# Graph layer on one core: scatters counted in half groups, dense turns waiting for half groups

### What does this kernel compute?

```python
x_i, x_j = x[dst], x[src]
key, msg, query = x_i @ Wk + bk, x_j @ Wm + bm, (x_j @ Wq + bq) / sqrt(DH)   # each (E, 4, 32)
scores = sum(query * key, axis=2)
alpha = softmax of scores over the edges of one src, times their number
out = segment_sum(msg * alpha, dst, N)
h = out @ W1 + b1
h = relu((h - mean(h)) * rsqrt(var(h) + eps) * gamma + beta)     # mean, var over the nodes
y = layernorm(x + h @ W2 + b2)
```

### What does the change do?

A group's tiles are scattered from the highest to the lowest, and counted as two parts: tiles 6 to 3 and tiles 2 to 0. The parts go round eight semaphores instead of four. `after(k)` no longer is a hand-made step function of k: it works out how many edges lie above the turn's lowest node (the mean and four standard deviations of the binomial), takes the tile of the lowest of them, and returns its part. `bound`, the highest node that each tile may hold without `late`, is written for each part, with 56 memsets instead of 28. For k = 0 to 8 the old order waited for the groups (in order of scattering) 0, 1, 2, 2, 3, 4, 4, 5, 6; the new one waits for the parts 1, 2, 3, 4, 5, 6, 8, 9, 10, where part q belongs to group q // 2. The last two turns waited for groups 25 and 27; now for parts 50 and 54, the latter being the packed group 27.

```diff
--- before.py
+++ after.py
@@ -57,21 +57,32 @@
 DENSE_TURNS = len(TURNS)
 
 
-FIRST = [0, 1, 4]
+FIRST = [U - 1, U - 2, 2]
 DENSE_SLOTS = {0: 1, 1: 2}
 PICKS = [(g, c, k) for g in DENSE_SLOTS for c in range(DENSE_SLOTS[g]) for k in range(c, U)]
+HALVES = [list(range(U - 1, 2, -1)), list(range(2, -1, -1))]
+PARTS = 2 * GROUPS
+RING = 8
+
+
+def part_tiles(q, together):
+    g = GROUPS - 1 - q // 2
+    if together and g in DENSE_SLOTS:
+        return [] if q % 2 else list(range(DENSE_SLOTS[g]))
+    return HALVES[q % 2]
+
+
+def sent_to(q, together):
+    return 16 * sum(len(part_tiles(b, together)) for b in range(q % RING, q + 1, RING))
 
 
 def after(k):
-    return k - min(k // 3, 4) + (2 if k == DENSE_TURNS - 2 else 3 if k == DENSE_TURNS - 1 else 0)
-
-
-def sent(s, together):
-    return DENSE_SLOTS.get(GROUPS - 1 - s, U) if together else U
-
-
-def sent_to(s, together):
-    return 16 * sum(sent(b, together) for b in range(s % 4, s + 1, 4))
+    share = math.sqrt(TURNS[k][0] / N)
+    edges = E * (1 - share) + 4 * math.sqrt(E * share * (1 - share))
+    lowest = max(0, int((E - edges) // P)) if TURNS[k][0] else 0
+    g, tile = divmod(lowest, U)
+    q = 2 * (GROUPS - 1 - g) + (0 if tile in HALVES[0] else 1)
+    return q - 1 if g in DENSE_SLOTS and q % 2 else q
 
 
 def pieces(k):
@@ -82,8 +93,10 @@
     return sum(len(pieces(i)) for i in range(k))
 
 
-def open_below(g):
-    return min([TURNS[k][0] for k in range(DENSE_TURNS) if after(k) < GROUPS - 1 - g])
+def open_below(q):
+    if GROUPS - 1 - q // 2 in DENSE_SLOTS:
+        q -= q % 2
+    return min([N] + [TURNS[k][0] for k in range(DENSE_TURNS) if after(k) < q])
 
 
 def build(nc, x, src, dst, Wk, bk, Wm, bm, Wq, bq, W1, b1, gamma, beta, W2, b2, y):
@@ -225,7 +238,7 @@
 
         laid = PS[3][:, 0:H * TILES]
         turned_weights = [PS[n][0:96, 0:GW] for n in (0, 1, 3, 1)]
-        first_z = [(PS[0][:, 512:512 + D], 0, 1), (PS[1][:, 0:3 * D], 1, 4), (PS[1][:, 512:512 + 3 * D], 4, U)]
+        first_z = [(PS[0][:, 512:512 + D], U - 1, U), (PS[1][:, 0:3 * D], 3, U - 1), (PS[1][:, 512:512 + 3 * D], 0, 3)]
         cells = [PS[2][:, 0:512], PS[2][:, 512:1024], PS[3][:, 0:512], PS[3][:, 512:1024]]
 
         pace = {n: sem(f"pace_{n}") for n in ("pool", "act", "dve", "pe")}
@@ -280,7 +293,7 @@
         d_done, v_done = sem("d_done"), sem("v_done")
         z_first = sem("z_first")
         e_relu, e_made, z_kept = sem("e_relu"), sem("e_made"), sem("z_kept")
-        e_out = [sem(f"e_out{h}") for h in range(4)]
+        e_out = [sem(f"e_out{h}") for h in range(RING)]
 
         def hold(eng, name, s, value):
             if isinstance(value, int):
@@ -465,23 +478,24 @@
             late = sp.value_load(late_i[0:1, 0:1], min_val=0, max_val=ROWS + 2)
 
             def load_z(s, last, together):
-                for b in range(max(0, last - 3), last + 1):
-                    sp.wait_ge(e_out[b % 4], sent_to(b, together))
+                for b in range(max(0, last - RING + 1), last + 1):
+                    if part_tiles(b, together):
+                        sp.wait_ge(e_out[b % RING], sent_to(b, together))
                 if s >= 4:
                     sp.wait_ge(z_moved, pieces_to(s - 3))
                 sp.dma_start(zin[s % 4][:, 0:TURNS[s][1] * D], turn_nodes(z_d, s)).then_inc(z_in[s % 4], 16)
 
             def work(together):
                 for s in range(DENSE_TURNS):
-                    load_z(s, after(s) if together else GROUPS - 1, together)
+                    load_z(s, after(s) if together else PARTS - 1, together)
                     if 5 <= s + 1 < DENSE_TURNS:
                         load_x(s + 1)
-                for s in range(GROUPS - 4, GROUPS):
-                    sp.wait_ge(e_out[s % 4], sent_to(s, together))
+                for q in range(PARTS - RING, PARTS):
+                    sp.wait_ge(e_out[q % RING], sent_to(q, together))
 
             with sp.If(late > 0):
-                for s in range(GROUPS - 4, GROUPS):
-                    sp.wait_ge(e_out[s % 4], sent_to(s, False))
+                for q in range(PARTS - RING, PARTS):
+                    sp.wait_ge(e_out[q % RING], sent_to(q, False))
                 work(False)
             with sp.Else():
                 work(True)
@@ -522,9 +536,9 @@
                         step(pool.memset(signs[32 * q:32 * q + 32, col:col + 1], -1.0))
                         step.settle()
             pool.sem_inc(consts, 1)
-            for g in range(GROUPS - 1):
-                step(pool.memset(bound[:, g * U:(g + 1) * U], float(open_below(g))))
-            step(pool.memset(bound[:, (GROUPS - 1) * U:TILES], float(N)))
+            for q in range(PARTS):
+                first = (GROUPS - 1 - q // 2) * U + HALVES[q % 2][-1]
+                step(pool.memset(bound[:, first:first + len(HALVES[q % 2])], float(open_below(q))))
             step(pool.memset(zring[:, 0:2, :], 0.0))
             step(pool.iota(seqno, [[1, SORT]], base=0, channel_multiplier=SORT))
             step(pool.iota(col_i[:, :], [[1, SORT]], base=0, channel_multiplier=0))
@@ -636,29 +650,32 @@
 
             pool.wait_ge(zeroed, 16 * CHUNKS)
 
-            def scatter(s, together):
+            def scatter(q, together):
+                s = q // 2
                 g = GROUPS - 1 - s
                 few = together and g in DENSE_SLOTS
-                if few:
-                    pool.wait_ge(z_dense, len(DENSE_SLOTS) - g)
-                elif s:
-                    pool.wait_ge(z_kept, s)
-                if s >= 4:
-                    pool.wait_ge(e_out[s % 4], (s // 4) * 16 * U)
-                for k in range(sent(s, together)):
+                tiles = part_tiles(q, together)
+                if tiles and q >= RING:
+                    pool.wait_ge(e_out[q % RING], sent_to(q - RING, together))
+                if tiles and q % 2 == 0:
+                    if few:
+                        pool.wait_ge(z_dense, len(DENSE_SLOTS) - g)
+                    elif s:
+                        pool.wait_ge(z_kept, s)
+                for k in tiles:
                     if s == 0 and k in FIRST:
                         pool.wait_ge(z_first, FIRST.index(k) + 1)
                     at = column(picked_i, g + k) if few else column(out_i, g * U + k)
                     pool.indirect_dma_start(out=z_d[:, :], out_offset=at, in_=group(big, g)[:, k * D:(k + 1) * D],
                                             in_offset=None, bounds_check=N - 1,
-                                            oob_is_err=False).then_inc(e_out[s % 4], 16)
+                                            oob_is_err=False).then_inc(e_out[q % RING], 16)
 
             with pool.If(late > 0):
-                for s in range(GROUPS):
-                    scatter(s, False)
+                for q in range(PARTS):
+                    scatter(q, False)
             with pool.Else():
-                for s in range(GROUPS):
-                    scatter(s, True)
+                for q in range(PARTS):
+                    scatter(q, True)
 
         @block.scalar
         def _(act):
@@ -769,7 +786,7 @@
                 if s >= 2:
                     act.wait_ge(e_made, s + 1)
                 h = group(big, GROUPS - 1 - s)
-                for a, b in ((0, D), (D, GW)) if s == 0 else ((0, GW),):
+                for a, b in ((GW - D, GW), (0, GW - D)) if s == 0 else ((0, GW),):
                     act.activation(ringA[:, s % 2, a:b], h[:, a:b], ACT.Relu, bias=bn[:, 7:8],
                                    scale=bn[:, 5:6]).then_inc(e_relu, 1)
 
@@ -1051,7 +1068,7 @@
                 step.settle()
                 step(dve.tensor_tensor(ends, ends, bound, ALU.is_ge))
                 step.settle()
-                step(dve.tensor_reduce(counted, ends[:, 0:TILES - U], AX.X, ALU.add))
+                step(dve.tensor_reduce(counted, ends[:, 0:TILES - len(HALVES[0])], AX.X, ALU.add))
                 step.settle()
                 dve.sem_inc(late_pe, 1)
 
@@ -1598,7 +1615,7 @@
                                           ALU.is_equal).then_inc(pick_made, 1)
 
             with dve.If(late > 0):
-                dve.wait_ge(e_out[(GROUPS - 1) % 4], 16 * U * (GROUPS // 4))
+                dve.wait_ge(e_out[(PARTS - 1) % RING], sent_to(PARTS - 1, False))
             for s in range(DENSE_TURNS + 1):
                 dense_turn(s)
             step.settle()
```

### What does the profiler show before the change?

One profiled execution on the slowest core, in us unless ns is written; L12 is line 12 of the kernel. 1 busy time (PEld: TensorE's weight loads), 2 busy tenths in 40 slices (PEclk: granted clock), 3 DMA queues, 4 the chain that ended last, 5 costly groups with the idle time before them and its releaser, 6 DMA issues. The chain is left out here.

```text
span 854.4 us, 8211 instructions
## 1 busy us (share of the span) xinstructions
PE 580.9 (68%) x2105; PEld 339.4 (40%) x2105; DVE 598.1 (70%) x1762; ACT 288.0 (34%) x510; POOL 603.5 (71%) x652
## 2 busy tenths in 40 slices
PE   1556456454676886675999468875788787787983
PEld 1222222232353553342444324433545445454741
DVE  5999999966101011058798698894379999999977
ACT  0121221201111101112100225664446667667545
POOL 7777777776677776776677567554677777777770
PEclk9975555556666557667899888997889998989885
DMA  2444445323111112135500436544389999999964
GB/s 63 163 145 168 139 139 177 130 93 130 43 53 53 52 53 52 46 95 179 218 2 2 114 101 192 178 117 143 124 284 352 397 376 367 372 383 370 365 244 178
DMA packets 47477, 146.38 MB, mean 171 GB/s; under 512 B 16991, under 2 KB 24748, under 8 KB 47420
## 3 DMA queue, kind: packets, MB, share of 16 engines
q1 hardware_dynamic: 21912, 67.74, 23.1%
q10 hardware_dynamic: 7748, 47.81, 14.1%
q0 software_dynamic: 17760, 30.20, 12.3%
HBM read 84.73 MB, written 64.14 MB: 174 GB/s over the span
## 5 line engine op out<-in xcount | busy, mean ns | idle before, releaser
L547 POOL DMA_INDIRECT rows<-in_x,src_i x189 | 191.3, 1012 | 59.3 <-issue 57.0
L652 POOL DMA_INDIRECT z_d<-big,out_i x182 | 178.9, 983 | 65.1 <-issue 54.2
L547 POOL DMA_INDIRECT rows<-in_x,pair_i x126 | 120.5, 957 | 47.7 <-issue 43.3
L1616 PE MATMUL ps<-ident,rows 128*128 128x128 f32 x322 | 67.4, 373 | 93.7 <-DMA rows<-in_x,src_i 52.8
L1616 PEld LDWEIGHTS ps<-ident,rows 128*128 128x128 f32 x322 | 52.3, 191 | 135.3 <-DMA rows<-in_x,src_i 71.7
L799 ACT ACTIVATE room<-room,lnsm 128x128 f32<-128x128 f32 x208 | 82.4, 481 | 2.2 <-DVE lnsm L1581 2.2
L1420 DVE SCALAR_TENSOR_TENSOR ringB<-ps,bkc,zring 128x896 f32<-128x896 f32 x12 | 13.8, 1151 | 82.4 <-PE ps L1612 82.4
L1611 PE MATMUL ps<-ringA,wm 128*128 128x512 f32 x56 | 52.4, 1034 | 23.7 <-ACT ringA L675 21.2
L1548 DVE BATCH_NORM_STATS2 lnst<-room 128x6 f32<-128x128 f32 x322 | 64.6, 278 | 0.8
L1573 DVE TENSOR_TENSOR room<-room,ps 128x512 f32<-128x512 f32 (+1 forms) x92 | 51.3, 611 | 19.4 <-PE ps L1894 19.4
L1881 PE MATMUL ps<-w,ringA 128*128 128x128 f32 x378 | 61.8, 313 | 0.0
(11 more groups left out here) (390 smaller groups left out, 1163.3 us busy)
## 6 DMA issues: line engine op xcount, KB each, us to landing
z_d<-zring ACTq DMA_DIRECT2D x24, 896.0 KB, 3.8
room<-in_x SPq DMA_DIRECT2D x22, 896.0 KB, 6.8
y<-room ACTq DMA_DIRECT2D x22, 896.0 KB, 9.6
rows<-z_d SPq DMA_DIRECT2D x14, 896.0 KB, 8.7
ringB<-z_d SPq DMA_DIRECT2D x7, 896.0 KB
zring<-z_d SPq DMA_DIRECT2D x6, 896.0 KB
room<-last_d SPq DMA_DIRECT2D x21, 224.0 KB, 3.3
zring<-in_x SPq DMA_DIRECT2D x5, 896.0 KB, 7.6
```

The lines of the kernel that those rows point to most:

```text
L547: pool.indirect_dma_start(out=rows[:, slot, k * D:(k + 1) * D], out_offset=None, in_=x[:, :], in_offset=column(table, t + k)).then_inc(don ...
L652: pool.indirect_dma_start(out=z_d[:, :], out_offset=at, in_=group(big, g)[:, k * D:(k + 1) * D], in_offset=None, bounds_check=N - 1, oob_i ...
L1616: last = pe.transpose(out[:, k * P:(k + 1) * P], data[:, k * P:(k + 1) * P], ident[:, :])
```

### How long did it take before?

| | before |
| --- | --- |
| time, median of 3 | 859.2 us (858.9 to 860.29) |
| profiled execution | 856.23 us, span 854.4 us |
| PE busy | 580.9 us (68%) |
| DVE busy | 598.1 us (70%) |
| ACT busy | 288.0 us (34%) |
| POOL busy | 603.5 us (71%) |
| scatters to z_d (L652) | 182, mean 983 ns, about 0.30 us between two |
| DMA share 640 to 700, 700 to 760, 760 to 800 us | 0.98, 1.00, 1.01 |

### Faster or slower?

Faster: a run takes 0.75% less time than it did.

The new kernel takes 853.0 us (median of 7 runs, 851.22 to 855.19), the kernel before 859.2 us (856.64 to 861.86): ratio 0.9925, 95% interval 0.9902 to 0.9947. The new profile's span is 849.4 us, the old one 854.4 us.

What follows compares the result with a forecast made beforehand. VectorE's train of dense turns, 8.28 us each, was taken as the bound, with its early start as the gain and GpSimd's scatters capping the end: 859.2 - 6.6 + 0.4 = 853.0 us, range 850.5 to 857.5.

Steps and rivals of the forecast that it cites:

- VectorE works without waiting from about 633 us on: Dense turns: VectorE's chain repeats every 8.28 us between statistics blocks, so work done there sooner by other engines buys nothing.
- Turns 1 and 2 stop starving: Start of dense turns: earlier loads land before VectorE needs them; 23.15 us becomes 16.56 us, 6.6 us gained.
- the train behind moves forward as a whole: Dense turns after the first two: the whole train starts earlier by the 6.6 us gained at its start.
- two to five half groups shorter: Waits of the turns after turn 2: each waits for two to five half groups of scatters less.
- The scatters set a cap at the last turn: End: scatters keep their pace, leaving 6.7 us of slack at the last turn; 0.4 us taken off as it becomes tight.
- The loss at the packing stays: Packing near 813 us: the turn VectorE starves on keeps its loss, since the packing follows VectorE's own pace.
- The 28 more memsets fall into idle time: Kernel start: 28 more memsets, about 1 us, fall into idle time of GpSimd.
- The rival, full DMA engines eating the gain: 640 to 820 us: earlier loads lengthen each other and scatters' landing, TensorE's clock low at packing; 861 us; slower 0.05.

### Why was the prediction right?

The prediction gave 853.0 us, and 853.0 us was measured. The main cause is that two waits were shortened together: the dense turns start sooner, and the rows of turn 27, the last but one, are asked for sooner. With every turn's wait put back the new kernel took 860.9 us; with only turn 27's wait short 859.3 us; with only turn 27's wait put back 859.2 us; with both parts short (turns 1 to 5 and 27) 854.6 us, and with all short 853.0 us. Neither part alone gives a gain beyond its interval.

The profiles say the same. Measured from the first scatter to the end of the span, the last stage took 263.2 us before, 263.8 us with only turn 27's wait short, 260.7 us with all waits short but that one, and 256.1 us with turns 1 to 5 and 27 short. In all four VectorE lost the same 4 us at the packing (12.03 to 12.15 us between two statistics instead of 8.1), so the 7.1 us do not come from TensorE's clock. That the forecast was met to 0.1 us is luck: the interval of the measured gain is 4.6 to 8.4 us, and one of the steps that the sum rests on failed.

- **VectorE works without waiting from about 633 us on, 8.28 us a turn.** Right. Its statistics stand 8.1 to 8.4 us apart in all kernels where VectorE doesn't starve.
- **Turns 1 and 2 stop starving, worth 23.15 - 16.56 = 6.6 us.** Right. They took 16.1 us, and turn 2 stood 7.1 us earlier from the first scatter. In the new kernel's profile turn 3 then lost 1.2 us (9.48 us instead of 8.28). ScalarE, ahead of turn 1's store, waited for the first store of `y`, which took 11.45 us, and so came late to its work for VectorE:

```profile
622.48 11.45 DMA y<-room
...
634.42 0.31 ACT L808 ACTIVATE lnsm<-lnsm,epsc 128x14 f32<-128x14 f32 x1 [3.89 <-DMA y<-room]
```

  It isn't shown that this comes with the change: in the three other profiles with the same early waits turn 3 took 8.27 to 8.28 us.
- **What the change can move is how early this train starts, and the train behind moves forward as a whole.** This step failed. With the early start and turn 27's old wait, the last stage was only 2.5 us shorter than before (260.7 against 263.2 us) and the time 859.2 us. The earlier train runs into a load that had just been early enough: before, TensorE waited 0.74 us for turn 27's rows and began with them 244.0 us after the first scatter; with the train ahead it waited 7.48 us and began at 243.5 us. The statistics then followed 5.6 us later, so by this distance (an estimate) the old kernel's could have started at 249.6 instead of 251.6 us: a room of 2 us, not of 7. Turn 27's wait for four tiles of the group instead of seven was part of the change, so the sum came out without it being in the reasons. The prediction gave the later turns waits that are two to five half groups shorter; that holds for most of them, but for turns 3, 6 and 27 it is one half group, and for turn 26 none.
- **The scatters set a cap at the last turn, 6.7 us between TensorE's start on its rows and VectorE's adding them; 0.4 us are taken off for it.** The size was right: the last turn's statistics came 6.9 us earlier, TensorE waited 3.09 us for its rows, and VectorE took 5.56 us to them instead of 5.20. In the new kernel's profile the cap had a second member one turn sooner: TensorE waited 5.23 us for the rows of turn 27, and VectorE took 9.87 us to its statistics instead of 7.49 us. What holds that load is the scatters ahead of it: with turn 27's wait old, it was asked for 237.1 us after the first scatter, and with seven scatters left out 229.0 us after it.
- **The loss at the packing stays.** Wrong for the new kernel's profile, where the granted clock stayed at 1.00 (2.4 GHz) through the packing and VectorE stood 8.09 us instead of 12.03 us between the statistics; right in the profile of the kernel with turns 1 to 5 and 27 new, at a granted clock of 0.50. The last stages are alike all the same, 256.2 and 256.1 us. The first of them gave the 3.9 us back, 1.2 us at turn 3, 2.4 us at turn 27 and 0.4 us at the last turn; in the second VectorE reached turn 27 by its own pace. So in these two profiles different things end last: the scatters where the packing cost nothing, VectorE where it did.
- **The 28 more memsets fall into idle time.** This step missed. They ran for 2.15 us instead of 1.1 us, and the first gather started at 14.40 us instead of 13.70 us (at 14.40 to 14.54 us in all seven kernels with 56 memsets). In the new kernel about 0.7 us stayed in the gathers that follow, which stand at 249.78 and 249.11 us some 235 us later; what of it is left at the first scatter can't be told, as that start varies by more than 6 us.
- **The rival, full DMA engines eating the gain, did not come.** From 640 to 700 us the DMA share was 1.01 instead of 0.98 at 390 instead of 374 GB/s, and VectorE's distance stayed at 8.3 to 8.4 us. The turns 6 to 26 neither lost nor gained by their shorter waits: with them old or new, turn 23 came 208.7 us and turn 26 237.0 us after the first scatter.

A row of GpSimd ends before its data have landed: the last scatter's row ends at 833.41 us, and the load that waits for it is issued at 836.01 us, 2.6 us later. The Trainium skill, "Perfetto Trace Analysis", section "DMA Instruction — SWDGE (GPSIMD)", says that the profiler's end for such a DMA is when its descriptors are generated, not when the data have moved; the trace agrees.

The load of turn 27, which SyncE issues, took 3.94 us until TensorE went on before, 4.75 us in the new kernel and 6.45 us with its wait put back, where a store of `y` and a load of `x` were issued within 0.4 us of it. Whether they are the reason was not tested.

### What carries over to other kernels?

When a train of turns is moved forward, look along its whole length for the input whose arrival doesn't move with it: a wait that ends just in time becomes the next limit, here the last but one turn, and a fix at either end alone shows no gain. So test coupled waits together and each alone, before one of them is called useless. Here a finer count paid only where the consumer starves; 21 of the 29 turns could keep their coarse waits. And where two profiles differ in something that the change doesn't touch, here the clock in the packing, compare kernels that are alike in it.

### What did the runs show beside that?

TensorE's granted clock fell to 0.50 while it worked without a pause: in the kernel with turns 1 to 5 and 27 new it was busy for 6.00 of 6.00 us in the stretch that ran at 0.50. In the 4 us ahead of the packing's slow part (798.76 to 802.76), at 1.00, it was busy for 2.75 us, and in the new kernel, whose clock stayed at 1.00, for 2.80 us at the same place of its train. The time up to the first scatter varied from 591.22 to 597.87 us over eight profiles, also between two kernels that are alike up to there (596.3 and 591.84 us); from there to turn 27 these two agree within 1.1 us (251.1 and 252.2 us). Comparing from a mark inside the span told apart what the span alone would have blurred.
